# Rotary products from unscaled projections, key scaling behind them, and four more groups of warm matmuls

**Profile.** One profiled execution on the slowest core, in us unless ns is written; L12 is line 12 of the kernel. 1 busy time (PEld: TensorE's weight loads), 2 busy tenths in 40 slices (PEclk: granted clock), 3 DMA queues, 4 the chain that ended last, 5 costly groups with the idle time before them and its releaser, 6 DMA issues.

```text
span 176.1 us, 3904 instructions; the slowest of 8 cores (171.3 to 176.1 us)
## 1 busy us (share of the span) xinstructions
PE 160.1 (91%) x1297; PEld 108.5 (62%) x1297; DVE 131.2 (74%) x497; ACT 127.2 (72%) x406; POOL 56.6 (32%) x82
## 2 busy tenths in 40 slices
PE   7969999999979999998998976998998689999993
PEld 5845446557745678775547853666782368776682
DVE  1367488677499996758699976669898899967453
ACT  3478699969589993876837996448889977752753
POOL 0004664765538355033122026020204246240000
PEclk9985899999999999999999997899999999999999
DMA  5999800000000001000002000001100020000001
GB/s 144 235 320 301 301 34 0 0 4 0 0 6 0 2 23 42 0 4 2 0 0 63 0 0 0 4 2 34 27 4 0 0 63 0 0 4 2 0 0 60
DMA packets 3251, 7.39 MB, mean 42 GB/s; under 512 B 544, under 2 KB 1696, under 8 KB 3104
## 3 DMA queue, kind: packets, MB, share of 16 engines
q1 hardware_dynamic: 2800, 6.63, 12.8%
q10 hardware_dynamic: 432, 0.53, 1.1%
HBM read 5.84 MB, written 0.26 MB: 35 GB/s over the span
## 4 chain that ended last, share of the span: by engine, by line
PE 68%; DVE 17%; ACT 10%; issue 2%; POOL 1%; DVEq 0%; ACTq 0%; POOLq 0%
PE ps_d L596 10%; PE ps_t L461 9%; PE ps_v L481 7%; PE ps_d L579 6%; PE ps_d L640 4%; PE ps_s L430 4%; PE ps_d L562 4%; PE ps_v L501 4%; PE ps_v L407 4%; ACT prob_local L681 3%; PE ps_d L621 2%; PE ps_d L510 2%; DVE prob_local L857 2%; PE ps_d L622 2%; PE ps_d L518 2%
## 5 line engine op out<-in xcount | busy, mean ns | idle before, releaser
L372 POOL TENSOR_TENSOR prob_causal<-prob_causal,inv_causal 128x256 f32<-128x256 f32 (+1 forms) x32 | 25.7, 827 | 33.7 <-DVE inv_causal L884 33.7
L877 DVE COPY probT<-ps_t 128x384 f32<-128x384 f32 (+1 forms) x40 | 24.2, 604 | 7.6 <-PE ps_t L461 7.4
L673 ACT ACTIVATE prob_causal<-prob_causal,nmx_causal 128x128 f32<-128x128 f32 x64 | 28.2, 446 | 1.3 <-DVE nmx_causal L842 1.3
L378 POOL TENSOR_TENSOR prob_local<-prob_local,inv_local 128x512 f32<-128x512 f32 x16 | 17.2, 1084 | 34.9 <-DVE inv_local L888 34.9
L681 ACT ACTIVATE prob_local<-prob_local,nmx_local 128x128 f32<-128x128 f32 x64 | 24.8, 391 | 2.9 <-DVE nmx_local L857 2.8
L596 PE MATMUL ps_d<-w_qkv,hs 128*128 128x512 f32 x48 | 25.8, 644 | 0.8 <-ACT raw L749 0.5
L857 DVE CUSTOM_DVE_ANT_0 prob_local<-ps_s,masks,rn 128x128 f32<-128x128 f32 x64 | 18.5, 345 | 2.5 <-PE ps_s L446 2.4
L388 POOL TENSOR_TENSOR raw<-raw,rn 128x256 f32<-128x256 f32 x16 | 9.6, 615 | 32.2 <-DVE rn L971 32.2
L461 PEld LDWEIGHTS ps_t<-tables,prob_causal 128*128 128x128 f32 x96 | 11.0, 143 | 12.0 <-issue 10.8
L461 PE MATMUL ps_t<-tables,prob_causal 128*128 128x128 f32 x96 | 16.9, 286 | 1.1 <-DVE probT L877 1.0
L621 PE MATMUL ps_d<-tables,rot 128*128 128x128 f32 x64 | 14.9, 277 | 2.2 <-DVE rot L271 2.2
(11 more groups left out here) (120 smaller groups left out, 344.7 us busy)
## 6 DMA issues: line engine op xcount, KB each, us to landing
w_qkv<-in_wqkv SPq DMA_DIRECT2D x1, 1536.0 KB, 13.9
vl<-vl SPq DMA_DIRECT2D x8, 128.0 KB, 2.3
w<-in_w SPq DMA_DIRECT2D x1, 768.0 KB, 15.9
w_v<-in_wv SPq DMA_DIRECT2D x1, 512.0 KB, 7.5
w_oa<-in_wo_a SPq DMA_DIRECT2D x1, 512.0 KB, 10.2
w_ol<-in_wo_l SPq DMA_DIRECT2D x1, 512.0 KB, 15.3
w<-in_w SPq DMA_DIRECT2D x1, 384.0 KB, 16.3
tables<-in_tables SPq DMA_DIRECT2D x1, 320.0 KB, 8.2
```

The lines of the kernel that those rows point to most:

```text
L372: last = nc.gpsimd.tensor_tensor(p, p, inv[0][:, two, t:t + 1].broadcast_to(p.shape), ALU.mult)
L378: nc.gpsimd.tensor_tensor(p, p, inv[1][:, i % NR[1], :].rearrange("p (w b) -> p w b", b=1).broadcast_to(p.shape), ALU.mult).then_inc(norme ...
L673: A(p[:, cols], p[:, cols], ACT.Exp, scale=-1.0, bias=nmx[0][:, slot, t:t + 1], accum_out=sums[0][:, slot, t:t + 1]).then_inc(exped, 1)
L877: V_.tensor_copy(probT[m][:, i % NPT[m], :], ps_t[:, 0:n]).then_inc(kept, 1)
```

**Old kernel.**

- median of 3 runs: 178.1 us (178.09 to 178.16)
- profiled execution: 177.92 us
- its span, slowest core (core 0): 176.1 us
- spans of cores 0 to 7: 176.1, 171.3, 171.7, 176.1, 175.3, 172.0, 175.1, 171.9 us
- mean granted TensorE clock of cores 0 to 7: 0.971, 1.000, 1.000, 0.970, 0.981, 1.000, 0.981, 1.000
- busy on core 0: PE, DVE, ACT, POOL: 160.1, 131.2, 127.2, 56.6 us
- longest waits of PE on core 0, in total: for GpSimd's `prob_local` 2.4 us, for `rot` 2.2 us, for `nmx_causal` 1.6 us

**Reference program.**

```python
x = L0_attn_x
mod = (_silu(L0_c) @ L0_wmod).reshape(L0_c.shape[0], 6, 1, -1)
...
h = _layernorm(x) * (1 + ca) + sa
x = x + ga * causal_attention(h)           # 16 heads, keys of 8, values of 64
h = _layernorm(x) * (1 + cb) + sb
x = x + gb * two_layers(h)
# one layer:
h = shift_token(x)
q, k, v = split(h @ wqkv)                  # 8 heads of 64
q = l2norm(q) * qs
k = l2norm(k) * ksc
q = q * cos * scale + rotate_half(q) * sin * scale
k = k * cos / scale + rotate_half(k) * sin / scale
x = x + local_attention(q, k, v) @ wo      # window 64, this block and the one before
h = layernorm(shift_token(x)) * lg + lb
a, g = split(h @ w1 + b1)
x = x + (a * gelu(g)) @ w2 + b2
```

**Modification.** VectorE makes both rotary products from the unscaled projection as soon as `raw` is there. GpSimd then scales the key half of each product, and TensorE waits for that. Four waits get warm matmuls: 12 ahead of the rest of the modulation, 8 and 14 ahead of turns 36 and 37 (the first two local heads' pairs of sequence 1), and 12 ahead of the first rotary transposes of sequence 1 in layer 1. The orders of all four engines are new.

```diff
-WARM = [16, 2, 12, 3, 12]
+WARM = [16, 2, 12, 3, 12, 12]
+WARM_TURNS = {36: 8, 37: 14}
+WARM_ROTARY = {(1, 1, 0): 12}
...
 ORDER = {
...
             def keys(s):
-                for l in range(DEPTH):
-                    for n in range(NU):
-                        pool.wait_ge(S["l_raw"][s], l * NU + n + 1)
+                for k in range(DEPTH * NU):
+                    l, n = k // NU, k % NU
+                    for m, product in enumerate((rot1, rot2)):
+                        pool.wait_ge(S["l_rot"][s], 2 * k + m + 1)
                         pool.wait_ge(S["l_newton"][s], 3 * (2 * l + n // NT + 1))
-                        k = raw[s][:, n, UW // 2:].rearrange("p (h d) -> p h d", d=DH)
-                        nc.gpsimd.tensor_tensor(k, k, rn[s][:, n, HL // 2:].rearrange("p (h b) -> p h b", b=1).broadcast_to(k.shape),
-                                                ALU.mult).then_inc(S["l_rawk"][s], 1)
+                        scaled = product[s][:, n, UW // 2:].rearrange("p (h d) -> p h d", d=DH)
+                        nc.gpsimd.tensor_tensor(scaled, scaled, rn[s][:, n, HL // 2:].rearrange("p (h b) -> p h b", b=1
+                                                ).broadcast_to(scaled.shape), ALU.mult).then_inc(S["l_rawk"][s], 1)
                         yield
...
-            def warm(n):
+            def warm(n, dst=ps_v[:, 0:T]):
                 for _ in range(n):
-                    mm(ps_v[:, 0:T], ones[:, 0:P], ones[:], start=True, stop=True)
+                    mm(dst, ones[:, 0:P], ones[:], start=True, stop=True)
...
-                    pe.wait_ge(normed, norms_done(i + 1))
                     if i:
                         pe.wait_ge(kept, i)
+                    warm(WARM_TURNS.get(i, 0), ps_t[:, 0:T])
+                    pe.wait_ge(normed, norms_done(i + 1))
...
                     need("kz", s, keys_done(s))
+                    warm(WARM[5], ps_v[:, T:])
                     modulation(mod_rest, range(2, 6))
...
-                    need("l_rot", s, 2 * k + 2)
+                    warm(WARM_ROTARY.get((s, l, n), 0), DB[n % 2][s][:, 0:T])
+                    need("l_rawk", s, 2 * k + 2)
...
             def rotary(s):
...
-                    need("l_rawk", s, k + 1)
+                    need("l_raw", s, k + 1)
```

More of the change, by code:

```diff
@@ L85 @@
     "pe": (
-        "aaaasasaatstatatbtbtstvtbbtvtstbtbtvtbbtsataaatvaaatasatattstaatatvtaatvtabatbatbbtsatvtavsbbbbtbtbv"
-        "tbbatbbvabaabaabbaasbbaasaattaatvtabvbabbababaabbsbaabbbsbbbbbtbbbtsvtbbtsvataaatavatbbtavabbabbaabb"
+        "aaaasaasatatastbtbtvtbbtstbtbtstvtbtbtstvtaaatvtstaaataatatasvtaataatatvtabtavtbabtsbbtbatavstbbbtbv"
+        "tbbatbvbaaabaabbbaasababaastatatvatavbbbbababaabbsbaabbbsbbtbbbbbbtsvbtbtstvtaaaavtabatbvaabbabbaabb"
         "bbabb"),
     "act": (
-        "aaaaaaeeeeeekaeeeaebkbeeecbbbkbeeecbkeebceeeekceeaeaekeeaaaaekceaaceaaaekaaecaecebbebbbbbbabbabbaabb"
-        "eeeeaaaaaababaaabbaaeebbbbbbebbbbeebbeeeaaaabbbb"),
+        "aaaaaaeeeaeekeaeebebkeebbbcbekbeeeeekcbeeecekeeeceeekaaecaaaakeaeaaceeaackaeaaecebbebbbbbbaabbbbaaeb"
+        "beeaeaaaaababaaabbeaaebbbbbbbebbbeebebeeaaaabbbb"),
     "dve": (
-        "aaammmmarmmmmrrakmmkrakmmrkmkbkmrmmbkrkmkmmrbmkrbkmmrkrmmakmmkrmkmarmkmrakaakmamxxrkaakaxxakxxrkmxkx"
-        "kmrmrbkmrkbrckbbbkbcbyabybyybayyyymamaarmmrkarrkakckaacaabxxxaaxbaxxxxmbbbmbrmrbbbmbbbyybyybkyrykmyr"
-        "ykrmckmrcmkakrrckakacbaabbbabbab"),
+        "aaammmmarmmarmmkarmkmrkmbmkrbkmkmrmmkbmrkmkrmmkmkrbmrkmmrkmkmrmkamrkarmmkaxakaxxaxkmamrkkaxaxxraxkmk"
+        "mkrrmkbmrkbrckbykbbycbbayybbyayybymaaamramrkmrakxrkacaxkxacbxxaaaxbxxambmbbrbrmbybybyybbmbkbyyybyrkm"
+        "rmrckkrmkcmrkarckkaacbaababbbbab"),
     "pool": (
-        "nnnnnlnnlnnnnlnnnlanaanannnnbbbbnnnnaaaannbbbnbnnnnn"),
+        "nnnnnlnnnllnnnlnnnaaaannaaaannnnbbbbbbbbnnnnaaaaaaaannbbbbbbbnbnnnnn"),
 }
```

**After the run.** New time over old: 0.978, so faster.

The changed kernel takes 174.26 us (median of 4 runs, 174.07 to 174.30) against 178.13 us before: a ratio of 0.978, 95% interval 0.9761 to 0.9799. The profiled execution took 174.26 us, its slowest core 172.5 us.

The account below looks back on a forecast made before the run. The prediction took TensorE, busy in 91% of the span, to bound the kernel. It summed 178.1 - 5.0 (clock falls) + 0.5 (warm-up overrun) - 0.5 (new orders) = 173.1 us, between 170.8 and 176.2.

Parts of the forecast that it names:

- The cores without a fall set the target: Whole span: if both clock falls go, the slowest core comes from 176.1 us to near 171.5 to 172 us.
- Both falls were priced at 5.0 us: TensorE on core 0, 10 to 24 and 108 to 112 us: full clock saves about 3.4 and 1.6 us.
- the 4.8 us between the two cores: Core 0 takes 176.1 us, core 1 171.3 us; the clock falls' 5.0 us were said to be about this difference.
- The new warm matmuls were named as what removes the falls: Behind the first keys (12) and ahead of local turns 36 and 37 (8, 14): three warm-ups lie at the falls.
- The 0.5 us charged for their overrun: Warm-ups at these waits, priced 1.3, 0.9 and 1.6 us, lie mostly inside waits; 0.5 us charged for the overrun.
- The new orders with the rotary change were credited 0.5 us: Rotary products: VectorE need not wait for the norms, GpSimd scales behind it; the new orders gain 0.5 us.
- A clock that falls in another wait, and GpSimd's longer queue: Clock falls in another TensorE wait and GpSimd's queue delays local probabilities: about 178.8 us; chance of slower 0.07.
- 9.9 had been estimated: GpSimd gets 16 more scaling steps of 0.62 us, 9.9 us, but is busy for only 32% of the span.

**Why the prediction was right in direction, near in size, and wrong in what it credited.**

**Main cause.** The time fell because TensorE's clock no longer drops on any core. Before, cores lost it at two waits, in the first causal stage and at the first local turns of sequence 1: on the slowest core the granted clock was 0.76 over 10 to 24 us and 0.59 over 108 to 112 us. That cost 2.45 and 1.66 us by the lag of this core behind one without falls. In the changed kernel every core has a clock of 0.998 or more. Two other runs without a fall settle what it took. The old kernel with the warm matmuls alone kept the clock and took 174.58 us against 178.09. The new kernel without them kept it as well and took 173.69 us. With one group of warm matmuls alone, in the first or in the second place, only the fall there went: 2.18 and 1.38 us.

**The cores without a fall set the target: right to half a microsecond.** The prediction expected 171.5 to 172 us for the slowest core, from cores that had no fall and took 171.3 to 172.0 us. It took 172.5 us, and 171.9 us without the new warm matmuls.

**Both falls were priced at 5.0 us: the mechanism right, the size too large.** The price was stretch times missing clock, 3.4 and 1.6 us. Measured by lag they cost 2.45 and 1.66 us, 4.1 together, so the first fall was the mis-sized term. In part of its stretch TensorE stood idle at the low clock (no matmul from 12 to 13 us, clock 0.66), and that idle time ended with VectorE's maxima, after the same 1.56 us on both cores. The core at full clock also waited 0.23 us for GpSimd there, which the slow core did not. The rest of the difference was not traced. The 5.0 us seemed to agree with the 4.8 us between the two cores, but that was luck: 0.7 us of those came from a late start, ahead of any fall.

**The new warm matmuls were named as what removes the falls: the step that failed.** They suffice, and in the new schedule they are not needed. Filling these two waits of the old orders with projections (which also moved some steps beside them), without a new warm matmul and without the rotary change, left every core at a clock of 0.999 or more, though at 176.95 us. The new orders hold such projections in both places, which the prediction did not read out of them. In the new kernel the new warm matmuls only cost: 174.26 with them, 173.69 without, 0.57 us. The 0.5 us charged for their overrun was the right size.

**The new orders with the rotary change were credited 0.5 us: about right beside warm matmuls, far too little by themselves.** With the new warm matmuls on both sides they bring 174.58 - 174.26 = 0.3 us, where the intervals of the two overlap. Without them on either side they bring 178.09 - 173.69 = 4.4 us. The two remedies replace each other: 3.5 us by one, 4.4 by the other, 3.9 by both. At equal clock the new schedule ends nearly where the old one did (171.1 to 171.9 us against 171.3 to 172.0), so beyond the clock the orders and the rotary change together bring hardly anything. What the rotary change does within the new orders was not separated.

**A clock that falls in another wait, and GpSimd's longer queue: the danger is real, in half of its steps, and off the path here.** The key scaling took 11.1 us more of GpSimd's time (20.7 against 9.6; 9.9 had been estimated). In the new orders without the new warm matmuls TensorE waits for it once, 0.8 us, and no clock falls. With the rotary change alone in the old orders the kernel became 7.1 us longer: TensorE waited 8.8 us for scaled products on the slowest core, and behind the longest of these waits the clock fell on all eight. For the local probabilities, which the prediction thought would be late, TensorE waited no longer: 1.9 us on that core, against 2.4 before.

Corrected, the sum is 178.1 - 4.1 for the falls + 0.6 for the warm matmuls - 0.3 for orders and rotary = 174.3 us.

The Trainium skill, page "TensorE: Matmul & The Clock Gate", section "What's actually happening", says that the clock has two levels, 1.2 and 2.4 GHz, and that activity is what releases the higher one. The rows agree: on the slowest core before, the clock fell while TensorE waited (0.66 over 12 to 13 us, with no matmul), read 0.50, the lower level, from 13 to 18 us, and 1.00 again from 20 us, behind stretches with TensorE busy. For matmuls with few rows, whose work is shorter than the wait for the next operand, the Trainium skill advises, on the same page "TensorE: Matmul & The Clock Gate", section "HAM oscillation — how this bites in real kernels", to restructure the loop so that the engine stays warm. The new orders follow that idea by other means, with projections put into two waits: all cores are at 1.000, 0.57 us below the same orders with the new warm matmuls.

Left open: how much of the 2.6 us that the old orders with filled waits lost around the local turns would come back with ScalarE's order changed too. That was not tried. Nor was the new order without the rotary change, since VectorE's products stand ahead of the norms in it.

**What to carry to other kernels.**

When cores with the same program differ by several microseconds, compare their granted clock by stretch first; the cores without a fall show what can be won, and the lag between two cores at the same instruction shows what each fall costs. A wait at which the clock falls can be filled with work that is due anyway, and that beat warm matmuls here only where the orders of all engines were made for it (173.69 us); filled in the old orders it took 176.95 us, against 174.58 with warm matmuls. A change that brings both should be timed without the warm matmuls, and reordering one engine means going through the orders of all that feed it.

**What the runs showed of the hardware that was not expected.**

Which cores lose their clock changes from run to run of the same kernel. In two runs of the kernel before on one chip the cores took 175.1, 171.7, 175.1, 173.5, 172.0, 174.8, 173.2, 176.0 us and 172.1, 176.2, 176.2, 173.0, 171.9, 174.4, 175.1, 173.1 us. In one execution the first fall was long on two cores (0.76 over 10 to 24 us) and short on two others (0.88); with the second fall these cores had mean clocks of 0.97 and 0.98. In 19 of 20 runs of the kernel before, the slowest of eight cores shows 0.97, so the time stays at 177.6 to 178.4 us while a single core moves by 4.5 us. In the other run no core is below 0.98, and it took 176.84 us. The same 1.56 us wait ended in a fall on one core and in none on another. No run here shows what decides between them.

GpSimd's scaling step of 128x256 took 615 ns in the mean before, 674 ns in the kernel after, and 850 ns with the rotary change in the old orders. There it often ran right behind VectorE's products. What lengthens it was not tested.
